# State-space layer with feed-forward gate: half of the multiplication by C on GpSimd instead of VectorE

### What does this kernel compute?

```python
xn = layernorm(x)                              # (2, 1024, 1024), float32
proj = xn @ W_in.T
x, gate = proj[..., :2048], proj[..., 2048:]
x = silu(causal_conv4(x) + conv_b)
ssm = x @ W_x.T                                # 64 + 16 + 16 columns
ts, Bm, Cm = rms(ssm[:64]), rms(ssm[64:80]), rms(ssm[80:96])
dt = softplus(ts @ W_dt.T + b_dt)

def step(state, inp):                          # state: (2, 2048, 16)
    dA = exp(dt_t[..., None] * A)
    state = state * dA + (dt_t * u_t)[..., None] * B_t[:, None, :]
    y = einsum('bdn,bn->bd', state, C_t)       # multiply by C, sum over the 16 states
    return state, y

s = (scan(step) + x * D) * silu(gate) @ W_out.T
g = silu(gelu(xn @ inter_w + inter_b) @ output_w + output_b)
out = x_in + s * g
```

### What does the change do?

The first of the two multiplications by C moves from VectorE to GpSimd, which starts it when the scans of states 0 to 7 are done. VectorE multiplies states 8 to 15 itself, then waits for GpSimd's signal ahead of the sum over states. The load of the next C waits for both.

```diff
@@ broadcast_c
             if c + half > 0:
                 eng.wait_ge(weighted, STEPS * (2 * c + half))
+                eng.wait_ge(pool_weighted, STEPS * (2 * c + half))
@@ scan_rest, on VectorE
                 quarter_scan(U, 3)
 
                 dve.wait_ge(c_full, 16 * (2 * c + half + 1))
-                dve.wait_ge(decay_free, U * 4 + 4)
-                dve.tensor_tensor(work[:, 0:N // 2, 0:TS], work[:, 0:N // 2, 1:], cbc[:, 0:N // 2, :], ALU.mult)
                 dve.wait_ge(decay_free, U * 4 + 6)
                 dve.tensor_tensor(work[:, N // 2:, 0:TS], work[:, N // 2:, 1:], cbc[:, N // 2:, :], ALU.mult)\
                     .then_inc(weighted, 1)
                 dve.tensor_scalar(carry[:, chan(g, s, k)].unsqueeze(2), work[:, :, TS:], 1.0, None, ALU.mult)\
                     .then_inc(carried, 1)
                 dve.wait_ge(weighted, U + 1)
+                dve.wait_ge(pool_weighted, U + 1)
@@ on GpSimd
+            def weigh(c, half, g, s, k):
+                U = unit_no(c, half, g, s, k)
+                pool.wait_ge(c_full, 16 * (2 * c + half + 1))
+                wait(pool, decay_free, U * 4 + 4)
+                pool.tensor_tensor(work[:, 0:N // 2, 0:TS], work[:, 0:N // 2, 1:], cbc[:, 0:N // 2, :], ALU.mult)\
+                    .then_inc(pool_weighted, 1)
@@ GpSimd's order of work in a step
+                            weigh(c, half, g, s, 0)
                             if more and half == 1 and s > 0:
                                 store_dt(c + 1, g, s, 0)
                             store_y(c, half, g, s, 0)
+                            weigh(c, half, g, s, 1)
                             if more:
                                 store_input(c + 1, half, g, s)
```

More of the change, by code:

```diff
@@ L193, in build @@
         dtu_full, driven, carried, weighted = sem("dtu_full"), sem("driven"), sem("carried"), sem("weighted")
+        pool_weighted = sem("pool_weighted")
         summed, skipped, unit_done, y_stored = sem("summed"), sem("skipped"), sem("unit_done"), sems("y_stored", 2)
```

### Where does the old version spend its time?

The page is one execution under the profiler, slowest core; times in us unless marked ns, Lnnn a source line. Parts: engine busy times, 40 slices in busy tenths (PEclk is TensorE's granted clock), DMA queues, the critical chain, the costliest instruction groups (busy, mean ns, idle before and its releaser), DMA issues.

```text
span 4362.8 us, 33949 instructions
## 1 busy us (share of the span) xinstructions
PE 3442.0 (79%) x8088; PEld 1573.7 (36%) x8088; DVE 3881.4 (89%) x2774; ACT 1746.3 (40%) x3196; POOL 256.5 (6%) x448
## 2 busy tenths in 40 slices
PE   8969888677768888969797887768885697758876
PEld 3324333233323333323333433323332343434435
DVE  3349999799998999889998999979998799979995
ACT  2335433354644334255553433345464223223331
POOL 1000000000000000000000000000000000000000
PEclk9979998888888989989898988889987898879988
DMA  3253222422235222523235222243234432253223
GB/s 114 91 125 110 100 101 74 108 90 87 93 108 159 101 91 100 124 87 111 88 133 166 96 93 85 95 113 109 93 108 131 145 106 96 100 124 104 93 93 138
DMA packets 211155, 466.85 MB, mean 107 GB/s; under 512 B 27504, under 2 KB 117616, under 8 KB 210992
## 3 DMA queue, kind: packets, MB, share of 16 engines
q1 hardware_dynamic: 148176, 326.48, 22.6%
q0 software_dynamic: 33920, 109.35, 6.9%
q10 hardware_dynamic: 28896, 29.36, 4.3%
HBM read 383.07 MB, written 82.05 MB: 107 GB/s over the span
## 4 chain that ended last, share of the span: by engine, by line
DVE 43%; issue 39%; PE 8%; DMA 4%; another core or an unknown queue 2%; ACT 2%; DVEq 1%; ACTq 0%; SPq 0%
DVE work L840 12%; DVE work L833 9%; DVE yt L881 6%; DVE work L875 6%; PE pm L434 5%; DMA cbc<-bc_d 3%; DMA bbc<-bc_d 1%; DVE facc L919 1%; DVE ut L908 1%; DVE yt L887 1%; ACT decay L613 1%; DVE dtu L848 1%; PE p_st L470 1%; DVE dtb L982 1%
## 5 line engine op out<-in xcount | busy, mean ns | idle before, releaser
L434 PE MATMUL pm<-xn,wts 128*128 128x512 f32 x3968 | 1775.7, 607 | 310.5 <-ACT hid L648 120.5
L613 ACT ACTIVATE decay<-unit,aneg 128x256 f32<-128x256 f32 x2048 | 863.2, 497 | 1786.1 <-DVE work L840 1651.9
L434 PEld LDWEIGHTS pm<-xn,wts 128*128 128x128 f32 x3968 | 768.8, 195 | 1299.8 <-issue 1162.5
L840 DVE TENSOR_TENSOR_SCAN work<-decay,work 128x1028 f32<-128x1028 f32 x512 | 1160.1, 2286 | 34.8 <-ACT decay L613 34.2
L434 PE MATMUL pm<-hid,wts 128*128 128x512 f32 x2048 | 921.2, 610 | 190.6 <-ACT hid L658 128.7
L881 DVE TENSOR_REDUCE yt<-work 128x256 f32<-128x4096 f32 x128 | 958.6, 7489 | 0.0
L833 DVE TENSOR_TENSOR work<-bbc,dtu 128x1024 f32<-128x1024 f32 x512 | 617.6, 1209 | 46.4 <-DMA bbc<-bc_d 46.3
L434 PEld LDWEIGHTS pm<-hid,wts 128*128 128x128 f32 x2048 | 398.8, 196 | 704.7 <-issue 649.4
L873 DVE TENSOR_TENSOR work<-work,cbc 128x2048 f32<-128x2048 f32 x128 | 290.0, 2266 | 104.3 <-DMA cbc<-bc_d 104.3
L434 PE MATMUL p_out<-yin,wts 128*128 128x512 f32 (+1 forms) x800 | 299.1, 528 | 0.0
L875 DVE TENSOR_TENSOR work<-work,cbc 128x2048 f32<-128x2048 f32 x128 | 292.1, 2282 | 0.0
(11 more groups left out here) (121 smaller groups left out, 1831.9 us busy)
## 6 DMA issues: line engine op xcount, KB each, us to landing
wts<-in_w SPq DMA_DIRECT2D x256, 512.0 KB, 3.4
unit<-spill SPq DMA_DIRECT2D x128, 384.0 KB, 4.1
wts<-in_w_o SPq DMA_DIRECT2D x96, 512.0 KB, 4.2
wts<-in_w_x SPq DMA_DIRECT2D x64, 512.0 KB, 3.3
wts<-in_w_g SPq DMA_DIRECT2D x64, 512.0 KB, 3.3
spill<-ut POOLq DMA_DIRECT2D x120, 256.0 KB, 2.3
y_d<-yt POOLq DMA_DIRECT2D x128, 128.0 KB, 3.6
bbc<-bc_d ACTq DMA_DIRECT2D x7, 2048.0 KB, 30.3
```

Of the source, the lines that this page charges most:

```text
L434: mm = pe.matmul(out, lhsT=wts[:, slot, k], rhs=rhs[:, k], start=start and k == 0, stop=stop and k == 7)
L613: ins = act.activation(decay[:, q % 2, i, 1:], unit[:, k, 0], ACT.Exp, scale=aneg[:, bass.ds(a, 1)])
L840: dve.tensor_tensor_scan(flat, decay[:, q % 2].rearrange("p n t -> p (n t)"), flat, 0.0, ALU.mult, ALU.add).then_inc(decay_free, 1)
```

### What were the times without the change?

| | |
|---|---|
| time, median of 2 runs | 4367.47 us (4365.99 to 4368.95) |
| profiled execution's own span | 4362.8 us |
| VectorE (DVE) busy | 3881.4 us, 89% |
| TensorE (PE) busy | 3442.0 us, 79% |
| ScalarE (ACT) busy | 1746.3 us, 40% |
| GpSimd (POOL) busy | 256.5 us, 6% |
| VectorE busy in 400 to 800 us / 1600 to 2000 us / 3200 to 3600 us | 397.4 / 367.1 / 357.8 of 400 us |
| TensorE busy in the same stretches | 333.2 / 332.3 / 299.0 of 400 us |
| chain of waits that ended last | DVE 43%, issue 39%, PE 8%, DMA 4% of the span |

### Did it help?

New time over old: 1.063, so slower.

| | before | after |
|---|---|---|
| time, median | 4367.47 us | 4642.24 us (4640.81 to 4643.66, 2 runs) |
| ratio | | 1.063, 95% interval 1.061 to 1.065: slower |
| profiled execution's span | 4362.8 us | 4642.1 us |
| VectorE busy | 3881.4 us | 4080.4 us |
| VectorE idle in the span | 481.4 us | 561.7 us |

A forecast was written before the change was run, and what follows sets the result against it. VectorE was taken to bound the kernel where the change acts. Each of 128 units gains about 4.4 us and loses 2.27, 270 us in all; idle time and waits absorb some 30: plus 240, 4607 us, range 4430 to 4710.

The forecast's parts named there:

- VectorE bounds the kernel where the change acts: In the stretches of the scan VectorE is 89 to 99% busy and bounds the kernel; TensorE, 79% busy, comes second.
- 290 us come off: On VectorE, one multiplication of 2.27 us goes from each of 128 units, 290 us in all.
- GpSimd needs about 4.4 us, taken from its memset at 0.86 ns an element: GpSimd's moved multiplication, two inputs of 2048 elements: 3.5 us, or 5.3 us with a write not overlapped; estimate 4.4 us.
- The 8.0 us of VectorE's remaining work don't hide it, as the two shut each other out: After the second scan, VectorE's drive, two scans and own half read two SBUF tensors; they and GpSimd's multiplication exclude each other.
- the forecast's middle way: Engines share the port in small pieces; VectorE still loses more than a microsecond a unit, near 4500 us.
- The sum: plus 2.1 us a unit, 270 us: Each unit's chain gains about 4.4 us and loses 2.27: plus 2.1 us, 128 times, 270 us.
- VectorE's idle time takes in 30 us: VectorE's idle time and waits on other engines absorb some 30 us of the 270, leaving plus 240.
- The number: Whole kernel: 4607 us, range 4430 to 4710; slower by over 2%: 0.71, within 2%: 0.07.
- The other side, 4140 us if the engines didn't disturb each other: 4.4 us vanish in 8.0; 128 times 2.2 us come off VectorE, TensorE's waits return a fifth; faster by over 2%: 0.22.

### Why was the prediction right?

**The main cause.** The kernel became 6.3% slower (4367.47 to 4642.24 us) because VectorE and GpSimd shut each other out: in 125 of 128 units one VectorE instruction stood still until GpSimd's multiplication was over, 3.8 us a time and 471 us in all, to save a multiplication of 2.27 us (290 us in all). Two test kernels show it, in both of which VectorE does all its multiplications itself, waits for nothing of GpSimd's, and holds only half of B. With GpSimd multiplying an unrelated tile, a VectorE instruction was still held beside 127 of 128 multiplications, and the kernel took 4693.71 us; with GpSimd clearing that tile instead, for the same 3.6 us, it took 4316.7 us, 377 us less, and no scan was held.

**VectorE bounds the kernel where the change acts.** Right. What was put on VectorE came out in the time: between the two test kernels above the holds differ by 375 us and the times by 377 us. In the changed kernel VectorE is busy for 199 us more and idle for 80 us more, the 279 us by which the profiled span grew, while TensorE's busy share fell from 79% to 75%.

**290 us come off.** Right, one multiplication of 2266 ns in each of 128 units is gone. VectorE's instructions overlap their neighbours by some 0.08 us, so somewhat less than the sum of their lengths is saved.

**GpSimd needs about 4.4 us, taken from its memset at 0.86 ns an element.** Close, and partly by luck: 4.4 us was the middle between two bounds, 3.5 us without and 5.3 us with a write that isn't overlapped, and no run shows which of the two happens. Where nothing delays it, the multiplication takes 4.17 us. The Trainium skill, page "GPSIMD Engine Reference", section 3.1, gives 4497 ns for an addition of this size, 8% more than this kernel's traces show for the multiplication. The mean row says 5568 ns, but that includes the time in which GpSimd itself waited for VectorE.

**The 8.0 us of VectorE's remaining work don't hide it, as the two shut each other out.** This carried the forecast, and it was a judgement: no row of before had the two at work together. It was right, and in a sharper form than stated. A scan beside GpSimd isn't slowed, it stops: in one unit it takes 6.19 us instead of 2.29, 2.2 of which lie behind GpSimd's end, while 439 of the 512 scans keep their length. That also answers the forecast's middle way, a sharing in small pieces at near 4500 us. The Trainium skill, page "SBUF — State Buffer", section "Who interferes with whom", says the same of these pairs: a VectorE instruction with two SBUF inputs contends with a GpSimd instruction that reads SBUF, not with one that only writes, and the one behind blocks fully. The runs agree with this. GpSimd's multiplication, which reads, held scans and drives (the multiplications by B); its clearing, which only writes, left them at 2287 and 1210 ns; and when the multiplication was moved beside the sum over states, which has one input, that sum took 3.86 us in the median against 3.79 for its undisturbed half. A GpSimd instruction that reads one input, or computes without reading, wasn't tried.

**The sum: plus 2.1 us a unit, 270 us.** The direction was right, the term of the hold too large: 3.8 us was measured where 4.4 was put. GpSimd's multiplication itself takes 4.17 us, and some 0.26 us of it, in the mean, had passed when the held instruction's record begins (taking its start as its end less 4.17 us); three units held nothing. 471 - 290 = 181 us instead of 270.

**VectorE's idle time takes in 30 us.** This step was wrong, in its sign. Idle time grew by 80 us. 72 of them are three waits at the starts of chunks, where GpSimd stood in its own queue behind a store of `facc` (39 us at one of them), a clearing and two DMA issues, while VectorE had finished all but the sum. With GpSimd's wait and clearing put behind its multiplications the kernel took 4586.51 us, 56 us less (51 by the ratios to the kernel before, which was run with each). The forecast looked at how long GpSimd's instruction is, not at what stands ahead of it in GpSimd's queue.

**The number.** 4607 us was forecast and 4642 measured, inside the range. That it came so near is in part luck, as two errors mostly cancel. By the profiled executions, which are 279 us apart, the holds and the saving come to 90 us less than put (181 for 270), and the rest to some 128 us more: 98 us were added, 72 of waits for a late GpSimd and a small rest of 26, where 30 were to be taken off. 19 us of that small rest are overlap between neighbouring VectorE instructions that was lost (their lengths add up to 198 us more than the busy time before, to 179 us more after).

**The other side, 4140 us if the engines didn't disturb each other.** It didn't happen. How much of it is to be had in another order, one kernel shows: there GpSimd multiplies while VectorE sums the other eight states, and VectorE then sums the product's half and adds the two. The multiplication holds no instruction, and the kernel takes 4323.81 us, 0.9906 of before (0.9889 to 0.9922), some 40 us less. Most of the 290 us go back in that order too: 110 us of waits for the product, 40 us of other idle time, 54 us for adding the two half sums, 18 us for summing in two parts, 28 us of lost overlap.

### What carries over to other kernels?

Before work goes from VectorE to GpSimd, look at what VectorE does during it, and count its SBUF inputs: beside scans and two-input multiplications GpSimd's 4.2 us held VectorE for 3.8 us, beside a sum over one input for none. The count alone isn't enough: a one-input TENSOR_SCALAR was held too, by up to 3.9 us. And where nothing is held, the gain can still be small (0.9% here), as waits and extra additions eat it. An idle engine (6% busy here) isn't a free one, and a light queue isn't an empty one: look also at what the helper's queue waits for just ahead of the moved instruction, since the bound engine now inherits those waits. In a trace such a hold showed as a maximum (6.4 us) far from an unchanged median (2.29 us), in instructions whose code wasn't touched.

### What did the runs show of the hardware that was not expected?

- GpSimd doesn't always go first when it comes first. In one unit of the changed kernel its multiplication was issued 0.27 us into a drive of VectorE and waited about 3 us, through that drive and the scan behind it, though the scan started 0.85 us after GpSimd's instruction; only the next scan stopped. Of the 73 units with a held scan, 51 have a GpSimd record of 7.0 to 7.1 us, against 4.17 undelayed, and in 58 it was the last of the four scans that stopped.
- A VectorE instruction with one input can be held as well. TENSOR_SCALAR on float32 in SBUF (0.48 us for 512 elements) was held by up to 3.9 us by GpSimd's multiplication, as was the copy of the carry (16 elements, 0.17 us, four times by 4.0 us), and, unlike the scans, also by a memset that reads nothing: 24 times by 1.5 us. So it isn't the count of inputs alone. The kernel before shows it already, in two rows that the forecast did not use: its memset of `facc` runs from 2395.56 for 3.51 us, and a TENSOR_SCALAR beside it, from 2397.04, takes 2.31 us (the fence below, from the timeline of the kernel before: start, duration). The Trainium skill, "SBUF — State Buffer", section "Who interferes with whom", names `tensor_scalar` among the operations that can enter the faster mode over both ports, which agrees with this row; the sum over states was never held.
```profile
2395.56 3.51 POOL L1231 MEMSET facc<- 128x4096 f32 x1 [40.02 <-DMA g_d<-facc]
...
2397.04 2.31 DVE L905 TENSOR_SCALAR ut<-xin,par 128x512 f32<-128x512 f32 x1 [2.30 <-ACT xin L627]
```

- GpSimd's multiplication of 2048 elements took 4.17 us on `work` and `cbc` and 3.6 us on one plain tile with itself. Whether the row length of 257 elements or the second tile makes the difference wasn't tried.
